# Fourteen VectorE operations instead of nineteen for choosing experts and rows in a Mamba and mixture-of-experts kernel

**Profile.** How to read it: one execution, slowest core, us unless ns; L and a number is a source line. 1 busy time by engine, 2 the same in 40 slices (tenths; PEclk the granted TensorE clock), 3 DMA queues, 4 the chain that set the end, 5 groups by cost and what they waited for, 6 DMA issues and landing times.

```text
span 772.4 us, 14802 instructions
## 1 busy us (share of the span) xinstructions
PE 653.9 (85%) x4299; PEld 556.7 (72%) x4299; DVE 609.0 (79%) x1838; ACT 444.3 (58%) x1225; POOL 499.9 (65%) x545
## 2 busy tenths in 40 slices
PE   5987898999999999999999998875789878876730
PEld 4865676788888888888887887765688867766730
DVE  4899999999999999999999887428226423678875
ACT  4885686878767877876886654411113211336545
POOL 1144453887887797887887875665656665655561
PEclk9899998999999999999999999988789897888875
DMA  8541110221211222121121136123222232645436
GB/s 304 193 137 41 45 42 28 63 59 57 65 50 61 66 59 60 52 63 59 55 66 53 32 109 226 55 71 89 78 76 79 80 87 83 186 133 150 141 93 218
DMA packets 62639, 70.76 MB, mean 92 GB/s; under 512 B 10335, under 2 KB 45285, under 8 KB 62304
## 3 DMA queue, kind: packets, MB, share of 16 engines
q1 hardware_dynamic: 52656, 52.79, 23.1%
q0 software_dynamic: 8608, 16.87, 6.4%
q10 hardware_dynamic: 1296, 0.16, 0.1%
HBM read 48.55 MB, written 23.01 MB: 93 GB/s over the span
## 4 chain that ended last, share of the span: by engine, by line
PE 46%; DVE 16%; issue 12%; another core or an unknown queue 5%; ACT 4%; DMA 2%; SPq 1%; DVEq 0%; POOL 0%; ACTq 0%; POOLq 0%
PE bank L793 6%; PE bank L802 5%; PE bank L728 5%; PE bank L860 5%; DVE xbcT_area L1120 4%; PE bank L748 4%; PE bank L776 3%; DVE decay_area L1128 3%; PE bank L847 2%; PE bank L809 2%; PE bank L857 2%; PE bank L761 2%; PE bank L864 2%; PE bank L768 2%
## 5 line engine op out<-in xcount | busy, mean ns | idle before, releaser
L602 POOL DMA_INDIRECT returned<-xT,slots_in x141 | 141.9, 1007 | 100.2 <-DVE xT L1422 57.7
L661 POOL DMA_INDIRECT dispatched<-rows,row_u x128 | 147.7, 1154 | 31.7 <-issue 31.6
L1120 DVE SCALAR_TENSOR_TENSOR xbcT_area<-raw,conv_w,xbcT_area 128x512 f32<-128x512 f32 x162 | 127.8, 790 | 2.5 <-ACT xbcT_area L975 2.4
L728 PE MATMUL bank<-xT 128*128 128x128 f32 x564 | 90.2, 319 | 33.7 <-issue 14.6
L728 PEld LDWEIGHTS bank<-xT 128*128 128x128 f32 x564 | 82.7, 229 | 39.1 <-issue 22.1
L920 ACT ACTIVATE raw<-bank 128x512 f32<-128x512 f32 (+1 forms) x71 | 39.8, 588 | 111.7 <-remote 68.9
L1422 DVE COPY xT<-bank 128x512 f32<-128x512 f32 (+1 forms) x36 | 24.4, 677 | 95.0 <-remote 75.7
L748 PE MATMUL bank<-xbcT_area,raw 128*128 x564 | 81.8, 300 | 11.9 <-issue 11.3
L748 PEld LDWEIGHTS bank<-xbcT_area,raw 128*128 128x128 f32 x564 | 77.2, 215 | 14.3 <-issue 14.2
L1128 DVE TENSOR_TENSOR_SCAN decay_area<-decay_area,ident_heads 128x512 f32<-128x512 f32 x64 | 85.6, 1338 | 0.0
L946 ACT ACTIVATE zs<-bank 128x256 f32<-128x256 f32 x64 | 24.4, 381 | 101.9 <-PE bank L761 101.5
(11 more groups left out here) (232 smaller groups left out, 1531.8 us busy)
## 6 DMA issues: line engine op xcount, KB each, us to landing
decay_area<-decay_rows SPq DMA_DIRECT2D x64, 256.0 KB
slots_in<-dispatched SPq DMA_DIRECT2D x141, 64.5 KB
hid<-returned SPq DMA_DIRECT2D x18, 256.0 KB
xT<-xT_dram SPq DMA_DIRECT2D x8, 512.0 KB, 8.3
x<-x_dram SPq DMA_DIRECT2D x8, 512.0 KB, 7.9
out_dram<-x SPq DMA_DIRECT2D x16, 256.0 KB
xT<-returned SPq DMA_DIRECT2D x14, 256.0 KB
returned<-xT,slots_in POOLq DMA_INDIRECT x141
```

The lines of the kernel that those rows point to most:

```text
L602: e.indirect_dma_start(returned, bass.IndirectOffsetOnAxis(ap=slots_in[sb_][:, n, D:ROW].bitcast(U32), axis=0), slots_out[b][:, n * P:(n + ...
L661: e.indirect_dma_start(dispatched, bass.IndirectOffsetOnAxis(ap=row_u[t % 2][:, m:m + 1], axis=0), rows[t % 3][:, k, c4, :], None).then_in ...
L728: mm = e.matmul(bank[:, off:off + P], w1_now[b][:, k * P:(k + 1) * P], slotsT[gr % len(slotsT)][:, n % 4 * P:(n % 4 + 1) * P], start=True, ...
L1120: e.scalar_tensor_tensor(o, r[:, n:n + W], conv_w[:, k, TAPS - 1 - n:TAPS - n], o, ALU.mult, ALU.add).then_inc(S["conv"])
```

**Old kernel.**

- median of 3 runs: 775.38 us
- profiled execution: 774.18 us, span 772.4 us
- TensorE matmul busy: 653.9 us (85%), 4299 instructions
- VectorE busy: 609.0 us (79%), 1838 instructions
- ScalarE busy: 444.3 us (58%)
- GpSimd busy: 499.9 us (65%)
- stretch 200 to 300 us: TensorE busy 99.78 us, VectorE 98.98 us, granted clock 1.00
- stretch 480 to 520 us: TensorE busy 32.30 us, VectorE 14.39 us, granted clock 0.91

**Reference program.**

```python
x = layernorm(x + mamba(x))      # 256 inner channels, 4 heads, state 128, conv of 4 taps
x = layernorm(x + moe(x))

def moe(xf):                     # 14 routed experts, 2 shared, hidden 256
    gates = softmax(xf @ router_w)
    top_v, top_i = top_k(gates, 2)
    masked = zeros_like(gates).at[arange(N)[:, None], top_i].set(top_v)
    masked = masked / (masked.sum(-1, keepdims=True) + 1e-9)
    routed = vmap(ffn)(rms_w, w1, w2)          # rms norm, silu(h @ w1) @ w2
    return einsum('end,ne->nd', routed, masked) + shared(xf)
```

**Modification.** The two comparisons with the chosen expert numbers become one over both choices, which reads the integer numbers directly, without the copy to float. The row numbers and the counts for the next tile come from one addition over five blocks (`row_of[:, 4]` takes the place of `next_row`). The two products become one, and the reduction, now a maximum, writes the integers itself. Semaphore counts follow: 8 of "top", 2 of "hot" and 3 of "rows_taken" a tile, where there were 9, 3 and 6. The four `max_index` get a wait on the last tile's `hot`, which reads `top_i` now, ahead of them.

```diff
@@ -302,13 +302,11 @@
         logits = sb("logits", [P, NC, NR])
         top_v = sb("top_v", [P, NC, 8])
         top_i = sb("top_i", [P, 4, 8], U32)
-        top_f = sb("top_f", [P, 4, TOP_K])
         hot = sb("hot", [P, TOP_K, 4, NR])
         chosen = [sb(f"chosen{i}", [P, 5, NR], BF16) for i in range(2)]
-        next_row = [sb(f"next_row{i}", [P, NR]) for i in range(2)]
-        row_of = sb("row_of", [P, 4, NR])
+
+        row_of = [sb(f"row_of{i}", [P, 5, NR]) for i in range(2)]
         row_hot = sb("row_hot", [P, TOP_K, 4, NR])
-        row_f = sb("row_f", [P, TOP_K * 4])
         row_u = [sb(f"row_u{i}", [P, TOP_K * 4], U32) for i in range(2)]
         gsum = sb("gsum", [P, NC])
         gden = sb("gden", [P, NC])
@@ -406,7 +404,7 @@
                 "sums": ("chunk_decays", n + 1), "turn": ("rows_copied", n + 1), "z": ("z_silu", n + 1),
                 "xb": ("bt", n + 1), "xbc": ("xbc_raw", 2 * n + 2), "gT": ("gT_copied", n + 1), "hidden": ("hidden_silu", n + 1),
                 "xnT": ("xnT_copied", n + 1), "routed": ("routed_silu", n + 1),
-                "router": ("logits", n + 1), "rank": ("rows_taken", 6 * n + 2), "out": ("y_sum", kept_upto(n)) if n % CPB else ("gated", n + 1),
+                "router": ("logits", n + 1), "rank": ("rows_taken", 3 * n + 1), "out": ("y_sum", kept_upto(n)) if n % CPB else ("gated", n + 1),
                 "slotsT": ("slots_turned", n + 1), "down": ("routed_out", n + 1),
                 "gram": ("state", n - 1) if n >= 2 else ("mix", n + 1),
             }[kind]
@@ -655,7 +653,7 @@
                         per = 4 if t == NT - 1 else 2
                         for m in range(n * per, min((n + 1) * per, 8)):
                             k, c4 = divmod(m, 4)
-                            on.wait_ge("rows_taken", 6 * t + 6)
+                            on.wait_ge("rows_taken", 3 * t + 3)
                             on.wait_ge("xn", 5 * t + 5)
                             on.wait_ge("row_targets", t + 1)
                             e.indirect_dma_start(dispatched, bass.IndirectOffsetOnAxis(ap=row_u[t % 2][:, m:m + 1], axis=0),
@@ -826,7 +824,7 @@
                 t = due(i, 15)
                 if t is not None:
                     ch, n5 = chosen[t % 2], 5 * NR
-                    on.wait_ge("hot", 3 * t + 3)
+                    on.wait_ge("hot", 2 * t + 2)
                     bank = dve_bank("rank", t)
                     e.matmul(bank[:, 0:n5], before_b[:], ch[:].rearrange("p c r -> p (c r)"), start=True, stop=False, skip_group_check=True)
                     for c in range(4):
@@ -1035,7 +1033,7 @@
             on = Once(e, S)
             on.wait_ge("consts", N_CONSTS)
             e.tensor_copy(ones_b[:], ones[:]).then_inc(S["consts_cast"])
-            e.tensor_scalar(next_row[0][:], expert_no, float(REGION), None, ALU.mult).then_inc(S["consts_cast"])
+            e.tensor_scalar(row_of[1][:, 4, :], expert_no, float(REGION), None, ALU.mult).then_inc(S["consts_cast"])
 
             on.wait_ge("d_skip_loaded", 16)
             for h in range(NH):
@@ -1174,48 +1172,40 @@
                 for c in range(4):
                     e.max(top_v[:, c0 + c, :], logits[:, c0 + c, :]).then_inc(S["top"])
                     yield
+                on.wait_ge("hot", 2 * t)
                 for c in range(4):
-                    on.wait_ge("top", 9 * t + c + 1)
+                    on.wait_ge("top", 8 * t + c + 1)
                     e.max_index(top_i[:, c, :], top_v[:, c0 + c, :], logits[:, c0 + c, :]).then_inc(S["top"])
                     yield
-                on.wait_ge("top", 9 * t + 8)
-                on.wait_ge("hot", 3 * t)
-                e.tensor_copy(top_f[:], top_i[:, :, 0:TOP_K]).then_inc(S["top"])
-                yield
-                on.wait_ge("top", 9 * t + 9)
-                on.wait_ge("rows_taken", 6 * t)
-                for k in range(TOP_K):
-                    e.tensor_tensor(hot[:, k], expert_no.unsqueeze(1).to_broadcast([P, 4, NR]), top_f[:, :, k:k + 1].to_broadcast([P, 4, NR]), ALU.is_equal).then_inc(S["hot"])
-                    yield
-                on.wait_ge("hot", 3 * t + 2)
+                on.wait_ge("top", 8 * t + 8)
+                on.wait_ge("rows_taken", 3 * t)
+                chosen_no = top_i[:, :, 0:TOP_K].rearrange("p c k -> p k c").unsqueeze(3).to_broadcast([P, TOP_K, 4, NR])
+                e.tensor_tensor(hot[:], expert_no.unsqueeze(1).unsqueeze(1).to_broadcast([P, TOP_K, 4, NR]), chosen_no, ALU.is_equal).then_inc(S["hot"])
+                yield
+                on.wait_ge("hot", 2 * t + 1)
                 on.wait_ge("rank", t - 1)
                 e.tensor_tensor(chosen[t % 2][:, 0:4, :], hot[:, 0], hot[:, 1], ALU.add).then_inc(S["hot"])
                 yield
 
             def rows_to_take(t):
                 bank, n5 = dve_ring.bank("rank", t), 5 * NR
-                now, then = next_row[t % 2], next_row[(t + 1) % 2]
+                of, now = row_of[t % 2], row_of[(t + 1) % 2][:, 4, :]
                 on.wait_ge("rank", t + 1)
                 on.wait_ge("consts_cast", 2)
-                on.wait_ge("rows_taken", 6 * t)
+                on.wait_ge("rows_taken", 3 * t)
                 if t in LEVELS:
-                    e.tensor_copy(total_a[:] if t == NA else totals[:, LEVELS.index(t) - 1], now[:]).then_inc(S["early_total"])
+                    e.tensor_copy(total_a[:] if t == NA else totals[:, LEVELS.index(t) - 1], now).then_inc(S["early_total"])
                     yield
-                e.tensor_tensor(row_of[:], bank[:, 0:4 * NR].rearrange("p (c r) -> p c r", r=NR), now[:].unsqueeze(1).to_broadcast([P, 4, NR]), ALU.add).then_inc(S["rows_taken"])
-                yield
-                e.tensor_tensor(then[:], bank[:, 4 * NR:n5], now[:], ALU.add).then_inc(S["rows_taken"])
-                yield
-                on.wait_ge("rows_taken", 6 * t + 1)
-                for k in range(TOP_K):
-                    e.tensor_tensor(row_hot[:, k], hot[:, k], row_of[:], ALU.mult).then_inc(S["rows_taken"])
-                    yield
-                on.wait_ge("rows_taken", 6 * t + 4)
-                e.tensor_reduce(row_f[:], row_hot[:].rearrange("p k c r -> p (k c) r"), AX.X, ALU.add).then_inc(S["rows_taken"])
-                yield
-                on.wait_ge("rows_taken", 6 * t + 5)
+                e.tensor_tensor(of[:], bank[:, 0:n5].rearrange("p (c r) -> p c r", r=NR), now.unsqueeze(1).to_broadcast([P, 5, NR]), ALU.add).then_inc(S["rows_taken"])
+                yield
+                on.wait_ge("rows_taken", 3 * t + 1)
+                e.tensor_tensor(row_hot[:], hot[:], of[:, 0:4, :].unsqueeze(1).to_broadcast([P, TOP_K, 4, NR]), ALU.mult).then_inc(S["rows_taken"])
+                yield
+
+                on.wait_ge("rows_taken", 3 * t + 2)
                 if t >= 2:
                     on.wait_ge(f"dispatched{t % 2}", (t // 2) * 128)
-                e.tensor_copy(row_u[t % 2][:], row_f[:]).then_inc(S["rows_taken"])
+                e.tensor_reduce(row_u[t % 2][:], row_hot[:].rearrange("p k c r -> p (k c) r"), AX.X, ALU.max).then_inc(S["rows_taken"])
                 yield
 
             def tiles_in(dst, rows, n, more, step, sem, made):
@@ -1294,7 +1284,7 @@
 
             def tables():
 
-                now = next_row[NT % 2]
+                now = row_of[(NT - 1) % 2][:, 4, :]
                 by_expert = expert_no.unsqueeze(1)
 
                 steps = [0]
@@ -1307,13 +1297,13 @@
 
                 def after(n):
                     on.wait_ge("table", n)
-                on.wait_ge("rows_taken", 6 * NT)
+                on.wait_ge("rows_taken", 3 * NT)
                 on.wait_ge("early_table", EARLY_STEPS)
                 on.wait_ge("early_total", len(LEVELS))
                 on.wait_ge("y_out", NC)
                 on.wait_ge("gated", NC)
-                step(e.tensor_copy(fill_row[:], now[:]))
-                last = step(e.tensor_copy(totals[:, SEGS - 2], now[:]))
+                step(e.tensor_copy(fill_row[:], now))
+                last = step(e.tensor_copy(totals[:, SEGS - 2], now))
                 after(last)
                 rows = step(e.scalar_tensor_tensor(rows_all, by_expert.to_broadcast([P, SEGS - 1, NR]), -float(REGION), totals[:], ALU.mult, ALU.add))
                 after(rows)
```

**After the run.** The kernel needs nearly the same time, 0.25% less.

The changed kernel takes 774.27 us (median of 20 runs, 770.82 to 776.76), beside 775.97 us for the kernel before on the same chip (20 runs, 773.43 to 778.61): a ratio of 0.9975, 95% interval 0.9964 to 0.9987, or 1.9 us less. Every ratio here is the recorded one, of a kernel's runs against runs of the kernel before on the same chip. It need not be the quotient of the two medians, which here differ by 1.7 us; where the two part by more, both are told. The profiled execution has a span of 771.4 us, where the one before had 772.4.

What follows compares the result with a forecast made beforehand. TensorE and VectorE were both taken as full, with TensorE's matmuls setting the pace beyond its waits. The terms -2.5 + 1.5 - 0.6 = -1.6 us led from 775.4 to about 773.8 us, range 770.5 to 777.5.

Steps and rivals of the forecast that it cites:

- The saving on VectorE: In each tile's choice and rows: merged comparisons, products and count and dropped casts save 0.6 us, 9.6 us in sixteen tiles.
- The saving comes back only up to TensorE's waits: In the loop, 113 to 640 us: of TensorE's 4.7 us of waits for VectorE's mix, about 2.5 us come back.
- The shorter chains move the table's step behind the residual additions: Early table, step 23 (`row_early`): fewer turns put it some 1.5 us later in its step, paid nearly in full.
- The tail: Last tile, where TensorE waits 5.0 us for `chosen`: its choice and rows on the path get about 0.6 us shorter.

**Why the prediction was right in its sum, and how its terms measured up.**

The forecast was 773.8 us, a gain of 1.6 from the 775.4 known then; measured was 774.27 us against 775.97, ratio 0.9975 (interval 0.9964 to 0.9987), which is a gain of 1.9 us by the ratio and of 1.7 by the medians. The main cause of the small gain: the change saves about 10 us of VectorE, of which some 3.0 us reach the end through the loop, because TensorE has next to no idle time there to give back (2.3 us of 290, and none afterwards); and the five operations fewer take five turns a tile from the table of the early slots, which moves its last steps behind other work and costs 1.6 to 2.0 us.

**The saving on VectorE, forecast at 0.6 us a tile: right.** From start to start a tile saves 0.64 us (0.27 in the choice, 0.28 in the products and the last cast, 0.09 for the separate count), and VectorE's busy time fell from 609.0 to 598.5 us. Both casts cost nothing in their new places: the comparison reads the integers itself, and the reduction that now writes integers took 258 ns, where the one that wrote floats took 270. A merged operation of 112 elements took 275 ns where each of the two of 56 had taken 213. The Trainium skill, page "VectorE: DVE Perf Modes", section "The TRN2 errata — SBUF-src ops pay a fixed extra latency per instruction", has the time of such an operation as a fixed part and one cycle of the 0.96 GHz clock an element; an estimate from that is 58 ns for 56 more elements. The trace has 62 ns, and so agrees.

**The saving comes back only up to TensorE's waits, forecast at 2.5 us: right in the mechanism, rough in the parts.** From 150 to 440 us TensorE was busy 287.67 of 290 us before and 290.00 after, so its 2.3 us of idle time there went away wholly; 1.8 of them were waits for VectorE's mix. Ten tiles, in which VectorE saves about 6.4 us, took 271.5 us before and 269.2 after, 2.4 us less. The saving beyond TensorE's idle time bought nothing there, and by the same reading another one on VectorE would not either: VectorE has 10.8 us to spare in the stretch now. The price to the end of the kernel comes from small copies that put VectorE's time back into the first twelve tiles of the changed kernel: its ratio went from 0.9975 to 1.0014, which is 3.0 us (1.3 to 4.8 by the two intervals), and ten tiles took 271.7 us again. The forecast had the 2.5 us come out of the 4.7 us in which TensorE waits for the mix, with the longest wait of 2.8 us shrinking by one tile's saving of 0.6. Those waits fell by only 1.7 us, to 3.0, and the longest by 0.3, to 2.5.

**The shorter chains move the table's step behind the residual additions, forecast at 1.5 us: right.** Two chains take turns with the 25 steps of the table of the early slots. Before, the step whose result the loads of the slots wait for (`row_early`) began 0.57 us ahead of four residual additions; after, 1.72 us behind their start, which is 2.3 us later in its step where 1.5 was forecast. TensorE's wait for those loads grew from 2.4 to 4.1 us, by 1.7. With the table's last four operations alone moved to this place, in the kernel before with all its other work kept, the kernel took 2.0 us more: 778.75 against 775.91 us, ratio 1.0026, interval 1.0011 to 1.0041 (2.8 us by the medians). With them alone moved back in the changed kernel, it took 1.6 us less than the changed one: ratio 0.9955, interval 0.9938 to 0.9972, which overlaps the changed kernel's. Both are near the forecast and a little above it.

**The tail, forecast at 0.6 us: seen in the trace, not tried alone.** The last tile's choice took 1.82 us from `logits` to `chosen` before and 1.55 after, and its rows 1.12 us from `row_of` to the table behind them before and 0.86 after; that is 0.53 us together. The wait of 5.0 us that the forecast put on the path, TensorE's for the last tile's choice, does not show after the change; one of 3.3 us for that tile's rows does. How much of the tail's saving reaches the end was not measured by itself. 3.0 - 2.0 + 0.5 = 1.5 us or, with the lower price of the table, 1.9 us, beside the measured 1.9. Each of the two large terms is known to a microsecond or more only, so this agreement does not show that no other term is there.

**Not forecast: the clock.** The profiled execution before has a granted clock of 0.66 at 120 to 130 us, behind a wait of 2.8 us of TensorE for the mix, and its loop then ran some 2.8 us behind the changed one, whose wait was 2.5 us and whose clock stayed at 1.00. It looks like a large gain by the change, and the medians do not bear it out. With two small copies in the first tile's choice the wait was 2.8 us again and the clock 0.83, but the time was no longer than the changed kernel's (ratio 0.9969, interval 0.9951 to 0.9986). The clock fell in three of the five profiles with a wait of 2.8 us (0.66, 0.83, 0.83) and in none of the three with 2.5 or 2.6 us. The Trainium skill, page "TensorE: Matmul & The Clock Gate", section "Part 1: The HAM clock gate (the "warmup" mystery)", says of the slow matmuls at a kernel's start that the hardware watches activity in a free-running window, and that their number therefore varies from run to run of the same kernel. That the fall behind a wait varies for the same reason is a reading which no run here tests; the five profiles with the same wait and different clocks are in line with it.

**What stays open.** With five empty turns a tile in the changed kernel, which put the table's steps back and touch nothing else that is computed, the ratio was 0.9930 (0.9911 to 0.9948), 3.5 us below the changed kernel, or 2.8 us by the medians; the table's place alone explains 1.6 to 2.0 of them. The empty turns also shift VectorE's order in every tile. In the profiled executions this kernel's ten tiles took 269.4 us, no less than the changed kernel's 269.2, so the loop is not where the rest lies. Its span is 3.8 us shorter, 767.6 against 771.4: its last tile's `chosen` begins 1.6 us earlier (506.93 against 508.54), and the part behind it takes 2.2 us less (260.7 against 262.9). The kernel before took 260.6 us there, and the changed one with the table's steps moved back by hand 262.5. So the rest seems to lie behind the last tile's choice. What it is was not tracked down, one execution of each kernel is thin evidence, and the intervals of the kernels with empty turns and with the steps moved by hand overlap a little.

Two more things are not separated. At 460 to 470 us, where the wait for the slots' loads lies, the granted clock was 1.00 before, 0.83 after, 0.90 where only the table's steps were moved late, and 0.83 too with empty turns, where that wait was 2.5 us; how much of the price of the table's place is the wait and how much the clock is not known. And the kernel before with all its operations but the fewer turns came out even (0.9992, 0.9975 to 1.0009), though its wait for the slots' loads was 4.2 us; its ten tiles took 270.1 us instead of 271.5, and that this makes up for the wait is a reading, not a measurement.

**What to carry to other kernels.**

Where operations of several chains are dealt out in turns, a removed operation also removes a turn from whatever rides along. Count the turns up to the step that a transfer waits for, before and after, and move that step by hand if it slips: here that is about as much as the whole gain. And where two engines are both full, the idle time of the other engine over the stretch, not the time saved on this one, is the limit of what comes back.

**What the runs showed of the hardware.**

A small operation's price here is mostly fixed: 56 more elements cost 62 ns on top of 213. A conversion between float and integer rides free on a comparison or a reduction; as an operation of its own on 8 elements it cost about 0.2 us from start to start, with the wait that it brings along (0.21 us for the cast of the chosen numbers, and 0.22 for the last one: the reduction and what follows it took 0.41 us with the cast and 0.19 without). And one wait of TensorE of 2.8 us was followed by a lower granted clock in three profiles and by the full clock in two. So two single profiles may part for no reason that lies in the kernels: the kernel before, and the same kernel with only the table's steps moved, which is the same up to the 64th step of its loop, had clocks of 0.66 and 0.83 behind this wait, and took 55.6 and 54.2 us from the first to the third tile's `logits`.
